# One full-array matmul for the running bias in a chunked scan, in place of four tiles

## The edit

add_b issues one matmul over all 128 partitions with a 128 x 128 matrix that has ones where row and column belong to the same head (16 partitions), instead of four matmuls of 32 x 32. The matrix is a new table at the end of the constants; it gets a tile of its own in scan and a load of its own on SyncE's queue, for which VectorE waits with the other loads of the set-up. The sums over the outputs (add_b_to_outputs) and mean_sum stay tiled.

```diff
--- before.py
+++ after.py
@@ -184,7 +184,7 @@
             @block.scalar
             def _(act):
 
-                act.dma_start(k.const[:], a.const).then_inc(small_loaded, 16)
+                act.dma_start(k.const[:], a.const[:, 0:k.const.shape[1]]).then_inc(small_loaded, 16)
                 for dst, src in smalls:
                     act.dma_start(dst[:], src.rearrange("(t p) -> p t", p=P), allow_slow_non_contiguous=True).then_inc(small_loaded, 16)
                 act.dma_start(b1[:], a.l1_b1.rearrange("(e o) -> e o", o=1)).then_inc(small_loaded, 16)
@@ -451,6 +451,7 @@
         "row_head": -1.0 * (p[:, None] // CS % 2 == np.arange(2)[None]) / HD,
         "chan_head": 1.0 * (p[:, None] // HD % 2 == np.arange(2)[None]),
         "tok_inv": np.broadcast_to(np.float32(1) / np.arange(1, CS + 1, dtype=np.float32), (P, CS)),
+        "head_ones": 1.0 * (p[:, None] // CS == p[None] // CS),
     }
 
 
@@ -899,6 +900,7 @@
             return ctx.enter_context(nc.psum_tensor("scan_" + name, [P, banks * 512], F32))
 
         tok, tok_inv = sb("tok", [P, CS]), k.tok_inv
+        head_ones = sb("head_ones", [P, P])
         mask = sb("pair_mask", [P, 3, PW])
         khead = sb("key_head", [P, 2])
         last_rate = sb("last_rate", [P, 1])
@@ -961,6 +963,7 @@
             @block.sync
             def _(sp):
                 sp.dma_start(tok[:], a.tok_delta.partition_broadcast(P)).then_inc(set_loaded, 16)
+                sp.dma_start(head_ones[:], a.const[:, k.const.shape[1]:]).then_inc(set_loaded, 16)
                 sp.wait_ge(zeroed, 1)
                 sp.dma_start(g2[:], a.ttt_w.rearrange("h (o d) -> h o d", o=1).broadcast_to([HEADS, CS, HD])).then_inc(set_loaded, 16)
                 sp.dma_start(gsum[0:P:CS, 0, :], a.b1.rearrange("h o d -> (h o) d")).then_inc(set_loaded, 16)
@@ -1115,8 +1118,7 @@
                     return last
 
                 def add_b(out, w):
-                    for r in range(PAIRS):
-                        nc.tensor.matmul(out[rows_of(r)], k.pair_ones[rows_of(r)], gsum[rows_of(r), w, :], start=True, stop=False)
+                    nc.tensor.matmul(out, head_ones[:], gsum[:, w, :], start=True, stop=False)
 
                 def add_b_to_outputs(r, half, n=HALF, first=0):
                     at = half * HALF + first
@@ -1239,7 +1241,7 @@
 
             @block.vector
             def _(dve):
-                dve.wait_ge(set_loaded, 16 * 4)
+                dve.wait_ge(set_loaded, 16 * 5)
                 dve.wait_ge(zeroed, 1)
                 step = Steps(dve, set_step)
 
@@ -1725,10 +1727,10 @@
 
         k = Core()
         k.x = sb("image", [P, CT, N])
-        k.const = sb("constants", [P, a.const.shape[1]])
+        k.const = sb("constants", [P, a.const.shape[1] - P])
         at = 0
         views = {}
-        for name, table in const_table().items():
+        for name, table in list(const_table().items())[:-1]:
             views[name] = k.const[:, at:at + table.shape[1]]
             at += table.shape[1]
         k.ident, k.group_mean, k.all_mean, k.minus_mean, k.ones = (
```

## The program it belongs to

```python
def step(carry, inp):
    W1c, b1c = carry
    xq, xk, xv, et = inp
    Z1 = xk @ W1c + b1c
    grad = _ln_l2_bwd(Z1, xv - xk, g, bb)
    Attn1 = jnp.tril(xq @ xk.swapaxes(-1, -2))
    b1_bar = b1c - jnp.tril(et) @ grad
    Z1_bar = xq @ W1c - et * Attn1 @ grad + b1_bar
    last_eta = et[..., -1, :, None]
    W1n = W1c - (last_eta * xk).swapaxes(-1, -2) @ grad
    b1n = b1c - (last_eta * grad).sum(-2, keepdims=True)
    return ((W1n, b1n), xq + _ln(Z1_bar, g, bb, EPS_IN))
```

## Where the time went without the edit

| | |
|---|---|
| time, median of 3 runs | 3388.56 us (3388.31 to 3390.05) |
| the profiled execution, its span | 3386.47 us, 3384.7 us |
| busy: VectorE, TensorE, weight loads | 2964.3 us (88%), 2357.1 us (70%), 1785.1 us (53%) |
| busy: ScalarE, GpSimd | 1253.5 us (37%), 1189.5 us (35%) |
| add_b's matmuls (L1119) | 6272 instructions, from 1177.1 to 2948.6 us, median 236 ns |
| granted TensorE clock, 1168 to 1170 us and 1400 to 2900 us | 0.50, 0.50 |

### One profiled run, no edit

One profiled execution on the slowest core, in us unless ns is written; L12 is line 12 of the kernel. 1 busy time (PEld: TensorE's weight loads), 2 busy tenths in 40 slices (PEclk: granted clock), 3 DMA queues, 4 the chain that ended last, 5 costly groups with the idle time before them and its releaser, 6 DMA issues. The chain is left out here.

```text
span 3384.7 us, 139400 instructions
## 1 busy us (share of the span) xinstructions
PE 2357.1 (70%) x55376; PEld 1785.1 (53%) x55376; DVE 2964.3 (88%) x10609; ACT 1253.5 (37%) x5613; POOL 1189.5 (35%) x1525
## 2 busy tenths in 40 slices
PE   0000000577776599999999999999999999846689
PEld 0000000344444377777777777777777777623379
DVE  8799999788889788888888888888888888779976
ACT  0300200255555344444444444444444444334455
POOL 0000000288888633333333333433433433244400
PEclk9999999999999755555555555555555555567689
DMA  4000000233333312212122122122122122132212
GB/s 157 0 0 0 0 0 0 73 130 131 131 135 127 119 37 41 43 42 44 41 42 43 41 43 44 40 42 43 41 42 44 40 43 43 31 127 93 87 56 103
DMA packets 380023, 197.92 MB, mean 58 GB/s; under 512 B 260016, under 2 KB 349368, under 8 KB 378296
## 3 DMA queue, kind: packets, MB, share of 16 engines
q1 hardware_dynamic: 369400, 189.38, 19.5%
q10 hardware_dynamic: 10048, 0.43, 0.2%
HBM read 98.14 MB, written 91.52 MB: 56 GB/s over the span
## 5 line engine op out<-in xcount | busy, mean ns | idle before, releaser
L1010 POOL TENSOR_TENSOR scan_pairs<-scan_raw_sb,scan_pair_mask 128x128 f32<-128x128 f32 x588 | 253.2, 457 | 1092.5 <-ACT scan_raw_sb L1049 1092.5
L1072 ACT ACTIVATE scan_sc_root<-scan_st 128x1 f32<-128x1 f32 x784 | 159.0, 203 | 806.0 <-DVE scan_st L1274 802.2
L1148 PE MATMUL scan_z_ps<-scan_lead,scan_pairs_scaled 32*32 32x32 f32 x6264 | 363.9, 245 | 5.0 <-DVE scan_lead L1285 3.4
L1002 POOL TENSOR_SCALAR scan_kq_blocks<-scan_kq_compact,constants 128x256 f32<-128x256 f32 x392 | 354.6, 920 | 9.3 <-DMA scan_kq_compact<-dram_kq_features 9.3
L728 PE MATMUL ps_qk<-constants,proj_w_nat 128*128 128x128 f32 x8 | 2.2, 435 | 509.5 <-DMA proj_b_row<-in_ttt_b_dram 509.5
L1154 PE MATMUL scan_w_ps<-scan_grad,scan_k_rows 32*64 32x32 f32 x6264 | 342.8, 300 | 1.0 <-DVE scan_grad L1295 0.6
L1148 PE MATMUL scan_z_ps<-scan_tail,scan_pairs 32*32 32x32 f32 x6264 | 281.5, 245 | 81.8 <-DVE scan_tail L1293 81.0
L424 DVE SCALAR_TENSOR_TENSOR pool<-pool,limits 128x12768 f32<-128x12768 f32 (+2 forms) x24 | 322.1, 13421 | 12.5 <-ACT pool L409 11.7
L1148 PEld LDWEIGHTS scan_z_ps<-scan_lead,scan_pairs_scaled 32*32 32x32 f32 x6264 | 275.2, 143 | 54.9 <-DVE scan_lead L1285 13.4
L1285 DVE SCALAR_TENSOR_TENSOR scan_lead<-scan_rows,scan_sc_root,scan_sc_yc 128x32 f32<-128x32 f32 x784 | 213.8, 273 | 84.0 <-DVE scan_sc_yc L1282 3.2
L1154 PEld LDWEIGHTS scan_w_ps<-scan_grad,scan_k_rows 32*64 32x64 f32 x6264 | 237.9, 200 | 66.1 <-DVE scan_grad L1295 1.5
(11 more groups left out here) (287 smaller groups left out, 6250.8 us busy)
## 6 DMA issues: line engine op xcount, KB each, us to landing
dram_scan_rows<-proj_row SPq DMA_DIRECT2D x98, 272.0 KB, 2.1
scan_rows<-dram_scan_rows SPq DMA_DIRECT2D x784, 34.0 KB, 2.0
dram_kq_features<-proj_kqT SPq DMA_DIRECT2D x98, 256.0 KB, 2.1
scan_kq_compact<-dram_kq_features SPq DMA_DIRECT2D x196, 128.0 KB, 2.4
image<-in_x_dram SPq DMA_DIRECT2D x8, 1568.0 KB, 19.7
dram_q_tokens<-proj_qk_rotated SPq DMA_DIRECT2D x98, 128.0 KB, 1.7
dram_scan_outputs<-scan_zbar SPq DMA_DIRECT2D x784, 16.0 KB, 1.6
fin_z<-dram_scan_outputs SPq DMA_DIRECT2D x14, 896.0 KB, 5.0
```

The lines of the kernel that those rows point to most:

```text
L1002: nc.gpsimd.tensor_scalar(kqE[:, p, :, :, j // 2, j % 2, :], kqc[:, j // 2, :, p * CH:(p + 1) * CH, :], k.chan_head[:, j % 2:j % 2 + 1], N ...
L1010: last = nc.gpsimd.tensor_tensor(out.rearrange("p n (h i) -> p n h i", i=CS), raw.rearrange("p n (o i) -> p n o i", o=1).broadcast_to([P, ...
L1148: last = nc.tensor.matmul(out[rows_of(r)], with_pairs[rows_of(r)], term[rows_of(r)], start=False, stop=stop)
```

## A guess before measuring

VectorE and TensorE run almost level in the chunk loop; where TensorE is late, its stream counts. 0.55 x 784 x 0.3 us, about 129 us more, shaded down a little, gave 3500 us, range 3435 to 3570.

## Measured

Slower: a run takes 4.2% more time than it did.

The kernel takes 3532.11 us (median of 4 runs, 3530.39 to 3533.17), the kernel before 3389.31 us beside it. The ratio is 1.0422, 95% interval 1.0408 to 1.0436.

What follows compares the result with a forecast made beforehand.

Steps and rivals of the forecast that it cites:

- The term of the cost: TensorE's stream in the chunk loop: bias line and line ahead take 0.66 to 0.76 us instead of 0.36, about 0.3 more per chunk.
- The 0.26 us in front: Chunk loop, TensorE: the full-array matmul can't interleave with the tiles before it, which alone take about 0.26 us.
- The upper end of 0.76 us: Upper end of the predicted 0.66 to 0.76 us for the bias line and the line ahead, in place of 0.36 us.
- The share of the chunks that pay: Chunk loop: TensorE waits for the tail in 79 of some 177 chunks, which absorb the extra; the other 55% or so pay.
- shaded down: The sum over the chunk loop was lowered a little for overlap of the wide weight load with running tiles.
- The new table and its load: Set-up: the load of the new table runs under the set-up.
- Fewer instructions: TensorE: eight instructions becoming two frees nothing that anyone waits for.
- The way to the other side: Full-array matmul raises the clock from 0.50; chunks take VectorE's 2.10 to 2.15 us, about 3290 us; chance of faster 0.09.

## Looking back

### Why the prediction was right in sum, and which of its terms were off

**The main cause.** The full-array bias matmul lengthens TensorE's instruction stream by 0.46 us per chunk: the bias line and the line ahead of it take 0.82 us in place of 0.36. In five of every sixteen chunks TensorE is what the next chunk waits for, so that they get longer by all of it, which makes 111 us. With the four tiles put back and everything else of the change kept, the kernel took 3387.97 us, ratio 1.0001 to the kernel before (0.9992 to 1.0011), so the 142.8 us come from the shape of this one matmul. Where TensorE is late, the time from one chunk's statistics to the next one's grew from 2.235 to 2.691 us, by all of the 0.46 us. Not all of the rest is lateness of TensorE: VectorE's busy time grew by 14.8 us, as some of its operations now run beside operations of GpSimd and last longer (last section).

**What the 0.46 us are.** The prediction put the cost in two places: a full-array matmul can't interleave with the tiles ahead of it, and it takes longer itself than the four tiles. The first was shown alone, and the second is what is left of the two lines. Before, the bias tiles followed 0.07 us behind the start of 32x32 tiles; with any other shape, 64x64 or 128x128, the gap is 0.26 us. With the four tiles kept but issued between lines of other shapes, the two lines took 0.52 us and the kernel 3428.78 us, 42 us more than before: that is the lost interleaving without any wide weights. With two matmuls of 64x64 they took 0.61 us and the kernel 3458.02 us, and the full array needs 0.82 us, with the same gap of 0.26 us in front in both. The order 3387, 3429, 3458, 3532 us follows 0.36, 0.52, 0.61, 0.82 us of stream.

The Trainium skill, page "TensorEngine Tiling (Array Packing)", section "Key Properties", says that changing the tiling mode, not just the tile, drains TensorE. The traces agree: behind a line of eight 32x32 tile instructions a line of the same shape starts after 0.07 us, a line of 64x32, 64x64 or 128x128 after 0.26 us. A change of shape costs here, as by that rule. Whether the array drains there, or the new shape only waits for the rows that the old one holds, no run here separates.

The Trainium skill, page "TensorE: Matmul & The Clock Gate", section "LDWEIGHTS (loading the stationary operand)", says that a weight load's time goes with the number of columns and not of rows. The traces agree in kind (rows x columns, mean of one load at a granted clock of 0.50): 152 ns for 32x32 and 144 ns for 64x32, 200 ns for both 32x64 and 64x64, 310 ns for 128x128. How much of the longer bias line is the loads and how much the matmuls, whose mean grew from 236 to 411 ns, no run separates.

**The term of the cost was too small.** The prediction took 0.3 us per chunk (0.66 to 0.76 in place of 0.36 us) and measured 0.46. It put the full-array matmul at 0.40 to 0.45 us, from four such instructions in a row in the set-up, which start about 0.2 us apart. In the loop the next line starts 0.56 us after it: a row of equal instructions doesn't show what it costs to hand over to lines of another shape. The 0.26 us in front were right. The upper end of 0.76 us doesn't follow from these terms, as 0.26 and 0.45 make 0.71 us.

**The share of the chunks that pay was too large.** The prediction took the 55% of the chunks in which TensorE showed no wait for the tail. What was paid is 143 us of 784 x 0.46 = 361 us, 40%. A stream without a recorded wait isn't a stream without slack. The prediction called TensorE late in chunks with products or output sums; late enough to pay in full it was behind chunks 4 and 5 of eight, which have both, and behind chunk 7 of odd tiles, which has products and mean_sum. Behind chunk 1, which has output sums but no products, TensorE showed no wait for the tail either, but there VectorE was still at the gradient sum when z was complete. From the statistics of chunk 2 to those of chunk 3, where this work lies, even tiles took 2.151 us before and 2.160 us with the two 64x64 matmuls, whose stream is 0.25 us longer: absorbed. With the full array they took 2.474 us in odd tiles, where the gradient sum ran undisturbed (0.29 us); that is 0.32 us over the 2.151 us, so that part of the 0.46 us is absorbed even there. With the full-array matmul only in the chunks 0, 1, 2, 3 and 6 of eight, the kernel took 3415.01 us: five eighths of these matmuls cost 28 us, where an equal cost for each would be 89 us. And of the 28 us, 23.6 us are longer operations of VectorE, and only 2.8 us are waits for z.

**The two errors cancel.** Predicted, before it was shaded down: 0.55 x 0.3 = 0.165 us per chunk, 129 us. Measured: 0.40 x 0.46 = 0.18 us, 143 us. The 0.40 is no measurement of its own but the 143 us divided by 784 x 0.46 us. The forecast of 3500 us owes its closeness in part to this luck.

**What was right as it stood.** The new table and its load run under the set-up and cost nothing. Fewer instructions freed nothing: 1568 where there were 6272, and the kernel is slower. The way to the other side, that the full array raises the granted clock, didn't happen: the clock is 0.50 from 1400 to 2900 us in both kernels.

### What to carry to other kernels

Count TensorE work in small tiles by how far apart the lines start, not by instructions or their durations: four tiles of 32x32 side by side behind others of the same shape cost 0.29 us here, the one full-array matmul that replaces them 0.56 us plus 0.19 us of lost overlap in front. Keep lines of the same tile shape next to each other, since the seams cost even when no matmul is changed (42 us from moving one line). And ask by period of the loop (from one chunk's statistics to the next one's), not by the mean, who pays: of 361 us of extra TensorE time only 143 us arrived in the kernel's time, and the waits alone didn't tell in which chunks.

### What the runs showed that was not expected

Some VectorE operations, the gradient sum and the one that writes scan_sc_yc above all, take up to about 0.4 us longer where an operation of GpSimd runs beside them, and the change shifted where the two meet. Others, as the tail with its 0.31 us, keep their time there. The mean time from the statistics of chunk 2 of a tile to those of chunk 3, here called period 2, and the mean duration of the gradient sum in it tell it:

| period 2 | before | after |
|---|---|---|
| even tiles: period, gradient sum | 2.151, 0.28 us | 2.741, 0.60 us |
| odd tiles: period, gradient sum | 2.456, 0.54 us | 2.474, 0.29 us |

Timeline before, in an odd tile, and then after, in an even one and in an odd one:

```profile
2035.45 0.62 POOL L995 TENSOR_TENSOR scan_g_lr<-scan_g,scan_rows 128x256 f32<-128x256 f32 x1
2035.48 0.64 DVE L1302 SCALAR_TENSOR_TENSOR scan_grad_sum<-scan_grad,scan_last_rate,scan_grad_sum 128x32 f32<-128x32 f32 x1
```

```profile
2009.87 0.63 POOL L998 TENSOR_TENSOR scan_g_lr<-scan_g,scan_rows 128x256 f32<-128x256 f32 x1
2009.91 0.64 DVE L1304 SCALAR_TENSOR_TENSOR scan_grad_sum<-scan_grad,scan_last_rate,scan_grad_sum 128x32 f32<-128x32 f32 x1
...
2029.13 0.25 DVE L1304 SCALAR_TENSOR_TENSOR scan_grad_sum<-scan_grad,scan_last_rate,scan_grad_sum 128x32 f32<-128x32 f32 x1
...
2029.44 0.62 POOL L998 TENSOR_TENSOR scan_g_lr<-scan_g,scan_rows 128x256 f32<-128x256 f32 x1
...
2029.64 0.23 DVE L1276 BATCH_NORM_STATS2 scan_st<-scan_z_ps 128x6 f32<-128x68 f32 x1 [0.25 <-PE scan_z_ps L1150]
```

Beside GpSimd's operation the gradient sum takes 0.64 us, alone 0.25. Before, the two met in odd tiles and the period was 0.31 us longer there than in even ones (2.456 less 2.151). After, they meet in even tiles, and in odd ones VectorE waits 0.25 us for z instead: TensorE's lateness took the place of the meeting, and the period looks unchanged. From the statistics of chunk 1 to those of chunk 4 the loop grew by 25 us in all even tiles and by 2 us in all odd ones, and neither is TensorE's share alone.

With the full-array matmul only in the chunks 0, 1, 2, 3 and 6 of eight, the two meet in even tiles as well, though TensorE is hardly ever waited for there:

```profile
2013.25 0.63 POOL L998 TENSOR_TENSOR scan_g_lr<-scan_g,scan_rows 128x256 f32<-128x256 f32 x1
...
2013.29 0.65 DVE L1308 SCALAR_TENSOR_TENSOR scan_grad_sum<-scan_grad,scan_last_rate,scan_grad_sum 128x32 f32<-128x32 f32 x1
```

VectorE's busy time grew by 23.6 us in that kernel, and by 14.8 us in the one with the full array in every chunk. That the meeting is what lengthens the operations is read from the traces; no run took it away.

The page after shows a granted clock of 0.5 in the second to seventh of its 40 slices, far ahead of the scan, where the page before shows 0.9 or more. TensorE shows next to no work there, and the first statistics of the scan start only 2.6 us later. Of 13 executions of the kernel before, 12 have a mean granted clock of 0.622 to 0.624 and take 3383.15 to 3388.95 us; the one with 0.703 takes 3387.20 us. So the mean clock can differ by this much without a difference in time.
